# A gated scan with two f32-grade projections: b of the scan in PSUM, four slots for the gate, and x loaded by the tile

## What was changed

b gets no tile of its own any more: VectorE writes it over ph in PSUM, where the scan reads it. ph grows from two to four banks, taking the two banks that only the turned weights used (pw), and the turned weights and the small columns move to py and to ph's slots 2 and 3. z and a have four slots too, and a is made in place of 1 - z, so that the wait for the slot moves from GpSimd's gate to ScalarE's. ph of step s now waits for the scan of step s - 4, z for b of step s - 4, and 1 - z for the scan of step s - 4; pz keeps two banks. From group 3 on x is loaded one tile (256 KB) per step, each load in step s for tile s + 12 and with a semaphore of its own out of eight, instead of 1 MB in every fourth step.

```diff
--- before.py
+++ after.py
@@ -49,7 +49,7 @@
 
     LAG = 8
     EXTRA_BACK = range(54, 62)
-    H_SLOTS, BF_SLOTS, X_SLOTS, SCALE_SLOTS = 10, 12, 3, 12
+    H_SLOTS, BF_SLOTS, X_SLOTS, SCALE_SLOTS, GATE_SLOTS = 10, 12, 3, 12, 4
 
     def backs(s):
         done = max(0, s - LAG) + sum(e < s for e in EXTRA_BACK)
@@ -146,10 +146,8 @@
         x_lo = sb("x_lo", [P, 2, TT, KB, P], F16)
         x_q = sb("x_q", [P, 2, TT, KB, P], BF16)
 
-        z = sb("z", [P, 2, GT], F32)
-        one_minus_z = sb("one_minus_z", [P, 2, GT], F32)
-        a = sb("a", [P, 2, GT], F32)
-        b = sb("b", [P, 2, GT], F32)
+        z = sb("z", [P, GATE_SLOTS, GT], F32)
+        a = sb("a", [P, GATE_SLOTS, GT], F32)
         h_first = sb("h_first", [P, 2, GT], F32)
         y_bf = sb("y_bf", [P, 2, GT], BF16)
         y_biased = sb("y_biased", [P, 2, GT], BF16)
@@ -157,12 +155,13 @@
         out_sb = sb("out_sb", [P, 2, BLOCKS, P], F32)
 
         pz = ps("pz", [P, 2, TT, P], F32)
-        ph = ps("ph", [P, 2, TT, P], F32)
+
+        ph = ps("ph", [P, GATE_SLOTS, TT, P], F32)
         py = ps("py", [P, 2, TT, P], F32)
-        pw = ps("pw", [P, 2, KB, P], F32)
 
         tile_loaded = [sem(f"tile{i}_loaded") for i in range(2 * TT)]
-        x_loaded = [sem(f"x_loaded{i}") for i in range(X_SLOTS)]
+        third_loaded = sem("third_loaded")
+        x_loaded = [sem(f"x_loaded{i}") for i in range(2 * TT)]
         x_again_loaded = [sem(f"x_again_loaded{i}") for i in range(2)]
         last_again_loaded = [sem(f"last_again_loaded{i}") for i in range(2)]
         w_loaded = [[sem(f"w{w}_loaded{i}") for i in range(EB - 1)] for w in range(2)]
@@ -278,6 +277,13 @@
 
             return of[:, blocks, eb * BLOCK:(eb + 1) * BLOCK]
 
+        def w_bank(w, eb):
+
+            return ph[:, 2 + w] if eb == 1 else py[:, w]
+
+        def b_of(s, tiles=slice(0, TT)):
+            return flat(ph[:, s % GATE_SLOTS, tiles])
+
         def first_bank(t):
 
             return (pz, ph)[t % 2][:, 1]
@@ -318,11 +324,15 @@
                     eng.dma_start(wnat[quad_parts(quad), first:last, w], w_rows(w, quad)[:, first:last]).then_inc(
                         w_loaded[w][first], 16)
 
-            def load_group(g):
-                if g >= X_SLOTS:
-                    sp.wait_ge(xn_ready, (g - X_SLOTS + 1) * TT)
-                rows = x_in[g // CHUNKS, g % CHUNKS * GT:(g % CHUNKS + 1) * GT, :].rearrange("(t p) d -> p t d", p=P)
-                sp.dma_start(x[:, g % X_SLOTS], rows).then_inc(x_loaded[g % X_SLOTS], 16)
+            def load_third():
+                rows = x_in[2 // CHUNKS, 2 % CHUNKS * GT:(2 % CHUNKS + 1) * GT, :].rearrange("(t p) d -> p t d", p=P)
+                sp.dma_start(x[:, 2], rows).then_inc(third_loaded, 16)
+
+            def load_later(t):
+
+                sp.wait_ge(xn_ready, t - X_SLOTS * TT + 1 if t < 5 * TT else t - 2 * TT + 1)
+                rows = x_in[t // TT // CHUNKS, t % (TT * CHUNKS) * P:(t % (TT * CHUNKS) + 1) * P, :]
+                sp.dma_start(x_tile(t), rows).then_inc(x_loaded[t % (2 * TT)], 16)
 
             def turn_first(to, of, ready, half, turned):
                 tiles = HALVES[half]
@@ -380,7 +390,7 @@
             load_tile(6)
             load_tile(7)
             sp.dma_start(kern[:], kern_in.rearrange("(k p) e -> p k e", p=P)).then_inc(kern_loaded, 16)
-            load_group(2)
+            load_third()
             for s in range(STEPS):
 
                 for g in range(1, G):
@@ -403,8 +413,8 @@
                 for g in range(G):
                     if s == AGAIN_STEP[g]:
                         load_again(g)
-                if s % EB == 0 and s // EB + 3 < G:
-                    load_group(s // EB + 3)
+                if s + X_SLOTS * TT < TILES:
+                    load_later(s + X_SLOTS * TT)
             sp.wait_ge(out_ready, LAST)
             sp.wait_ge(out_half_ready[0], 1)
             store_last(sp, 0, range(QUADS))
@@ -477,9 +487,7 @@
 
             def gate(s):
                 pool.wait_ge(one_minus_z_ready, s + 1)
-                if s >= 2:
-                    pool.wait_ge(h_ready, s - 1)
-                nc.gpsimd.tensor_scalar(a[:, s % 2], one_minus_z[:, s % 2], 1.0, A_EPS,
+                nc.gpsimd.tensor_scalar(a[:, s % GATE_SLOTS], a[:, s % GATE_SLOTS], 1.0, A_EPS,
                                         ALU.mult, ALU.add).then_inc(a_ready, 1)
 
             def tile(t):
@@ -534,7 +542,7 @@
 
             def split_w(w, eb):
                 act.wait_ge(w_turned, 2 * eb + w + 1)
-                nc.scalar.activation(w_hi[:, w, :, eb * P:(eb + 1) * P], (pw, py)[eb % 2][:, w], ACT.Copy).then_inc(w_hi_ready, 1)
+                nc.scalar.activation(w_hi[:, w, :, eb * P:(eb + 1) * P], w_bank(w, eb), ACT.Copy).then_inc(w_hi_ready, 1)
 
             def high_part(t):
                 g, i = t // TT, t % TT
@@ -599,14 +607,14 @@
                 act.wait_ge(pz_done, s + 1)
                 if s == 0:
                     act.wait_ge(cols_ready, 1)
-                if s >= 2:
-                    act.wait_ge(b_ready, s - 1)
-                nc.scalar.activation(z[:, s % 2], flat(pz[:, s % 2]), ACT.Sigmoid, scale=unscale[:, 0, s % EB:s % EB + 1],
+                if s >= GATE_SLOTS:
+                    act.wait_ge(b_ready, s - GATE_SLOTS + 1)
+                nc.scalar.activation(z[:, s % GATE_SLOTS], flat(pz[:, s % 2]), ACT.Sigmoid, scale=unscale[:, 0, s % EB:s % EB + 1],
                                      bias=cols[:, s % EB:s % EB + 1]).then_inc(z_ready, 1)
                 act.wait_ge(z_ready, s + 1)
-                if s >= 2:
-                    act.wait_ge(a_ready, s - 1)
-                nc.scalar.activation(one_minus_z[:, s % 2], z[:, s % 2], ACT.Identity, scale=-1.0,
+                if s >= GATE_SLOTS:
+                    act.wait_ge(h_ready, s - GATE_SLOTS + 1)
+                nc.scalar.activation(a[:, s % GATE_SLOTS], z[:, s % GATE_SLOTS], ACT.Identity, scale=-1.0,
                                      bias=1.0).then_inc(one_minus_z_ready, 1)
 
             sum_rows(0, 0)
@@ -679,9 +687,10 @@
             def tile_stats(t):
                 if t < 2 * TT:
                     dve.wait_ge(tile_loaded[t], 16)
-                elif t % TT == 0:
-                    g = t // TT
-                    dve.wait_ge(x_loaded[g % X_SLOTS], ((g - 2) // X_SLOTS + 1) * 16)
+                elif t < 3 * TT:
+                    dve.wait_ge(third_loaded, 16)
+                else:
+                    dve.wait_ge(x_loaded[t % (2 * TT)], ((t - 3 * TT) // (2 * TT) + 1) * 16)
                 v.bn_stats(stats[:, t % 4], x_tile(t)).then_inc(stats_done, 1)
 
             def tile_moments(t):
@@ -713,7 +722,7 @@
             def split_w_lo(w, eb):
                 cut = slice(eb * P, (eb + 1) * P)
                 dve.wait_ge(w_hi_ready, 2 * eb + w + 1)
-                v.tensor_tensor(w_lo[:, w, :, cut], (pw, py)[eb % 2][:, w], w_hi[:, w, :, cut], ALU.subtract).then_inc(w_lo_ready, 1)
+                v.tensor_tensor(w_lo[:, w, :, cut], w_bank(w, eb), w_hi[:, w, :, cut], ALU.subtract).then_inc(w_lo_ready, 1)
 
             def scale_bh(eb):
                 dve.wait_ge(row_inv_ready, eb)
@@ -780,7 +789,7 @@
                 dve.wait_ge(z_ready, s + 1)
                 if s < EB:
                     dve.wait_ge(bh_ready, s + 1)
-                v.scalar_tensor_tensor(b[:, s % 2], flat(ph[:, s % 2]), bh_scaled[:, s % EB:s % EB + 1], z[:, s % 2],
+                v.scalar_tensor_tensor(b_of(s), b_of(s), bh_scaled[:, s % EB:s % EB + 1], z[:, s % GATE_SLOTS],
                                        ALU.add, ALU.mult).then_inc(b_ready, 1)
 
             def scan_from(s):
@@ -794,7 +803,7 @@
                 start = scan_from(s)
                 dve.wait_ge(a_ready, s + 1)
                 dve.wait_ge(b_ready, s + 1)
-                v.tensor_tensor_scan(h_of(s), a[:, s % 2], b[:, s % 2], start, ALU.mult, ALU.add).then_inc(h_ready, 1)
+                v.tensor_tensor_scan(h_of(s), a[:, s % GATE_SLOTS], b_of(s), start, ALU.mult, ALU.add).then_inc(h_ready, 1)
 
             def add_y(k):
                 dve.wait_ge(h_ready, k + 1)
@@ -819,11 +828,11 @@
                 for half, tiles in enumerate(HALVES):
                     tokens = slice(tiles.start * P, tiles.stop * P)
                     dve.wait_ge(ph_half_done, half + 1)
-                    v.scalar_tensor_tensor(b[:, s % 2, tokens], flat(ph[:, (s + half) % 2, tiles]),
-                                           bh_scaled[:, eb:eb + 1], z[:, s % 2, tokens],
+                    v.scalar_tensor_tensor(b_of(s + half, tiles), b_of(s + half, tiles),
+                                           bh_scaled[:, eb:eb + 1], z[:, s % GATE_SLOTS, tokens],
                                            ALU.add, ALU.mult).then_inc(b_half_ready, 1)
                     dve.wait_ge(b_half_ready, half + 1)
-                    v.tensor_tensor_scan(h_of(s)[:, tokens], a[:, s % 2, tokens], b[:, s % 2, tokens], start,
```

(28 more changed lines are left out.)

## The computation

```python
def _layernorm(x, axis=-1, eps=1e-05):
    m = jnp.mean(x, axis=axis, keepdims=True)
    v = jnp.var(x, axis=axis, keepdims=True)
    return (x - m) / jnp.sqrt(v + eps)
...
# x (4, 2048, 512) f32; Wz, Wh (512, 512) f32; kernel (512, 512) bf16
def _L0_attn_ref(x, Wz, bz, Wh, bh):
    z = jax.nn.sigmoid(jnp.einsum('btd,ed->bte', x, Wz) + bz)
    h_tilde = jnp.einsum('btd,ed->bte', x, Wh) + bh
    log_a = jnp.log(1.0 - z + 1e-08)
    b = z * h_tilde
    return _parallel_scan_affine(log_a, b)    # h_t = a_t * h_(t-1) + b_t along the tokens
...
def _L0_ffn_ref(x, kernel, input_scale, kernel_scale, bias):
    # x in bf16, scaled and rounded to float8_e4m3fn, as the kernel is;
    # product in f32, times both scales, to bf16, plus bias
...
xn = _layernorm(x, axis=-1)
x = x + _L0_attn_ref(xn, Wz, bz, Wh, bh) + _L0_ffn_ref(xn, kernel, input_scale, kernel_scale, bias)
```

## The kernel as it stood

| | |
|---|---|
| median of 3 runs | 420.22 us (420.05 to 420.33) |
| profiled execution: time, span | 419.17 us, 417.4 us |
| TensorE matmul busy | 397.3 us, 95% |
| VectorE, ScalarE, GpSimd busy | 85%, 80%, 79% |
| granted clock of TensorE, mean | 0.992 |
| queue that carries loads, stores and transposes | 76.56 MB, 89.8% of 16 engines |
| x in loads of 1 MB | 14 issues, median 6.3 us to landing |

### Its profile

One profiled execution on the slowest core, in us unless ns is written; L12 is line 12 of the kernel. 1 busy time (PEld: TensorE's weight loads), 2 busy tenths in 40 slices (PEclk: granted clock), 3 DMA queues, 4 the chain that ended last, 5 costly groups with the idle time before them and its releaser, 6 DMA issues.

```text
span 417.4 us, 6531 instructions
## 1 busy us (share of the span) xinstructions
PE 397.3 (95%) x1884; PEld 185.8 (45%) x1884; DVE 353.0 (85%) x510; ACT 333.4 (80%) x544; POOL 329.7 (79%) x405
## 2 busy tenths in 40 slices
PE   3999998999899999999999999999999999999991
PEld 2754443444344444444444444444444444444450
DVE  4887979999999999999878777877877779997985
ACT  3975799799788888878888888888788889997560
POOL 5587799999999999999988787878887786845642
PEclk9999999999999999999999999999999999999996
DMA  7947088667999999999999899999989999999844
GB/s 229 302 151 169 10 152 202 125 127 197 208 231 187 237 166 201 229 198 217 196 227 194 200 180 170 222 178 230 183 209 162 214 192 205 198 188 187 155 102 101
DMA packets 174260, 77.54 MB, mean 186 GB/s; under 512 B 98956, under 2 KB 165004, under 8 KB 174220
## 3 DMA queue, kind: packets, MB, share of 16 engines
q1 hardware_dynamic: 173136, 76.56, 89.8%
q10 hardware_dynamic: 1084, 0.53, 0.5%
HBM read 36.18 MB, written 16.78 MB: 127 GB/s over the span
## 4 chain that ended last, share of the span: by engine, by line
PE 73%; POOL 14%; DVE 5%; issue 3%; DMA 2%; ACT 1%; SPq 1%; POOLq 0%; DVEq 0%
PE py L974 11%; PE pz L962 10%; PE ph L962 10%; PE pz L957 10%; PE ph L957 10%; PE ph L956 10%; PE pz L956 10%; POOL xn L454 3%; POOL rstd L442 2%; POOL var_eps L437 2%; POOL a L482 2%; POOL minus_mean L439 1%; POOL kq L468 1%; POOL out_sb L475 1%; SPq L336 1%
## 5 line engine op out<-in xcount | busy, mean ns | idle before, releaser
L956 PE MATMUL ph<-x_hi,w_hi 128*128 128x512 f16 (+1 forms) x256 | 95.9, 376 | 1.9 <-DVE b L783 1.8
L956 PE MATMUL pz<-x_hi,w_hi 128*128 128x512 f16 x252 | 95.5, 379 | 1.3 <-DMA x_hi<-n_hi 0.9
L957 PE MATMUL ph<-x_hi,w_lo 128*128 128x512 f16 (+1 forms) x256 | 95.8, 376 | 0.0
L957 PE MATMUL pz<-x_hi,w_lo 128*128 128x512 f16 x252 | 95.5, 379 | 0.0
L475 POOL TENSOR_TENSOR out_sb<-out_sb,x_again 128x512 f32<-128x512 f32 x56 | 81.8, 1464 | 9.7 <-DMA x_again<-in_L_attn_x_dram 5.8
L604 ACT ACTIVATE z<-pz,cols,unscale 128x512 f32<-128x512 f32 x64 | 49.5, 773 | 40.1 <-PE pz L962 40.1
L454 POOL TENSOR_SCALAR xn<-x_ring,minus_mean,rstd 128x512 f32<-128x512 f32 x64 | 63.7, 996 | 7.0
L741 DVE TENSOR_TENSOR n_lo<-xn,n_hi 128x512 f16<-128x512 f32 x60 | 44.4, 740 | 29.0 <-ACT n_hi L546 28.3
L482 POOL TENSOR_SCALAR a<-one_minus_z 128x512 f32<-128x512 f32 x64 | 42.4, 662 | 33.2 <-ACT one_minus_z L609 30.5
L962 PE MATMUL pz<-x_lo,w_hi 128*128 128x512 f16 (+1 forms) x260 | 65.9, 376 | 0.6 <-DMA x_lo<-n_lo 0.6
L962 PE MATMUL ph<-x_lo,w_hi 128*128 128x512 f16 (+1 forms) x264 | 66.0, 373 | 0.0
(11 more groups left out here) (93 smaller groups left out, 541.6 us busy)
## 6 DMA issues: line engine op xcount, KB each, us to landing
x_ring<-in_L_attn_x_dram SPq DMA_DIRECT2D x14, 1024.0 KB, 6.3
x_again<-in_L_attn_x_dram SPq DMA_DIRECT2D x56, 256.0 KB, 4.8
out_dram<-out_sb SPq DMA_DIRECT2D x56, 256.0 KB, 4.8
x_ring<-in_L_attn_x_dram SPq DMA_DIRECT2D x16, 256.0 KB, 5.9
out_dram<-x_ring SPq DMA_DIRECT2D x4, 256.0 KB, 4.1
out_dram<-out_sb SPq DMA_DIRECT2D x6, 128.0 KB, 2.6
w_natural<-in_L_attn_Wz_dram SPq DMA_DIRECT2D x8, 64.0 KB, 3.8
w_natural<-in_L_attn_Wz_dram SPq DMA_DIRECT2D x4, 128.0 KB, 3.8
```

The costliest lines, as they stand in the source:

```text
L956: pe.matmul(dst, w_hi[:, w, kb, cut], x_hi[:, slot, tiles, kb], start=(kb == 0), stop=False)
L957: pe.matmul(dst, w_lo[:, w, kb, cut], x_hi[:, slot, tiles, kb], start=False, stop=False)
```

## A guess before measuring

It took TensorE as the limit between the first steps and the tail, VectorE a close second. It summed 420.2 - 1.8 + 0.7 - 0.3 = 418.4 us and said 418.6 us, range 416.9 to 420.9 us.

## On the chip

The kernel now needs 0.85% less time.

The changed kernel took 416.45 us in the median of four runs (415.86 to 417.06) against 420.13 us before: ratio 0.9915, 95% interval [0.9892, 0.9937], so 3.7 us or 0.85% faster. The traced executions took 417.04 us and 419.17 us. The traced one of after started its second step 1.08 us later than that of before (20.75 us against 19.67 us); over the eight traces of before, after and the experiments this moment lies between 19.65 and 20.87 us, so part of it may be the scatter of the start.

The account below looks back on a forecast made before the run.

Parts of the forecast that it names:

- I take their times as unchanged: On VectorE, b operation (733 ns) and scan (1630 ns on average) keep their times when one SBUF operand becomes PSUM.
- the rival that it named: Scan or b operation slower from PSUM: 0.3 us more per step, kernel about 422 us; chance 0.15 for slower.
- 0.73 us that VectorE had to spare: From 120 us on, VectorE has only 0.73 us spare in 20 us, some 0.22 us per step of 6.05 us.
- The 1.8 us for the wait for b: TensorE's wait for b, past its first wait for x: four gate slots remove it, minus 1.8 us.
- The 0.7 us given back: Near 100 us, TensorE waits longer for turned x, as VectorE and GpSimd are over 90% busy: plus 0.7 us.
- The 0.3 us for the loads: Loading x by tiles puts less ahead of a transpose: minus 0.3 us of 1.5 us of TensorE's waits for turned x.
- The tail: End of the kernel: a serial chain on VectorE, claimed to keep its length.

## Review

### Why the prediction had the direction right and the size wrong

The prediction said 418.6 us: 1.8 us won by four slots instead of two, 0.7 us given back as a longer wait for turned x, 0.3 us won by the loads, VectorE's operations and the tail unchanged. These terms give 420.2 - 1.8 + 0.7 - 0.3 = 418.8 us and not the 418.4 us that it adds them up to. The kernel took 416.45 us, 3.7 us under the 420.13 us before, where 1.6 us was forecast.

**The main cause is where the scan reads b.** Before, the scan read a and b both from SBUF, and it and GpSimd held each other up: the scan took up to 2.34 us and 1.63 us in the mean of its largest group, and GpSimd's untouched operations of the normalisation 996, 916 and 540 ns in the mean (xn, rstd, var_eps). With b in PSUM the scan took 1274 to 1280 ns in the mean of every group of full width, the three GpSimd operations 795, 562 and 191 ns, and GpSimd's busy time fell by 64.5 us (329.7 to 265.2 us). With the place of b changed, a lead of two steps and 1 MB loads as before, the kernel took 416.16 us against 419.71 us of the kernel before on the same chip (ratio 0.9916), the whole gain. The banks and the new tiles of z and a don't make it: two kernels with four slots and 1 MB loads that differ in the place of b alone had the ratios 0.9917 (PSUM) and 1.0021 (SBUF). By the Trainium skill, GPSIMD Engine Reference, § 1. Specifications, GpSimd shares its SBUF interfaces with VectorE and they contend where a VectorE instruction has two SBUF inputs; the fall of the scan from 1630 to 1280 ns agrees. So does hy, which still reads two SBUF tensors and took 893 ns after, against 753 ns before: part of the contention moved to it, as 36 of its 49 operations now begin while GpSimd works on xn (918 ns in the mean), where 3 did before. The place of the b operation's output was moved in the same step and was not tried apart. Its own time hardly changed (733 and 742 ns), and 26 of GpSimd's var_eps operations ran wholly under it in the kernel before and took 192 to 193 ns, their shortest, so the trace shows no fight over it.

**"I take their times as unchanged" is the step that failed.** The prediction put the b operation and the scan at no change when one SBUF operand becomes PSUM. It asked only what PSUM costs the scan, and the rival that it named was a slower scan; GpSimd was in neither. The scan's largest group fell from 1630 to 1280 ns, and with the scans GpSimd's busy time fell by 64.5 us. The trace of the kernel before held the sign (shortest, median and longest in ns):

```profile
L797 DVE TENSOR_TENSOR_SCAN w_natural<-a,w_natural,b x27: 1283/1311/2336, 62.8 to 402.4; 128x512 f32<-128x512 f32 x27
L437 POOL TENSOR_SCALAR var_eps<-moments x64: 192/193/1141, 4.8 to 356.8; 128x1 f32<-128x1 f32 x64
```

and the same two after:

```profile
L806 DVE TENSOR_TENSOR_SCAN w_natural<-a,w_natural,ph x27: 1279/1280/1282, 61.2 to 400.7; 128x512 f32<-128x512 f32 x27
L447 POOL TENSOR_SCALAR var_eps<-moments x64: 190/191/243, 5.0 to 354.9; 128x1 f32<-128x1 f32 x64
```

Means (1630 and 540 ns) so far above the shortest on two engines at once were the sign of a mutual wait here, and the prediction looked at the mean of one of them only. Its 0.73 us that VectorE had to spare in the 20 us from 120 us on held that wait too: without it VectorE was busy there for 16.39 us in place of 19.27 us. The 422 us of its slower scan are not reached from its own 418.6 us either: 20 steps of 0.08 us are 1.6 us, which make 420.2 us before the tail.

**The 1.8 us for the wait for b: nearly the right size, the wrong cause.** In starts of matmuls the stall was 2.3 us, and it did go. But it goes too with the old waits put back around b in PSUM (0.17 to 0.19 us left between 45 and 80 us). And with four slots and b in SBUF, 1 MB loads, it goes as well but the kernel is not faster: 420.66 us against 419.71 us (ratio 1.0021, [0.9999, 1.0044]): in its traced execution the stalls for turned x grow from 1.54 to 3.56 us (0.83 us at 85 us, 2.73 us near 109 us) and a lower clock behind the last costs 1.69 us more. So the lead of four steps brought nothing alone, and the term was booked to it. That the kernel got faster, as forecast, is in this part luck: the reason given for it doesn't carry the gain.

**The 0.7 us given back** rested on VectorE and GpSimd being over 90% busy near 100 us. That a longer wait for x comes in place of the wait for b holds where b is in SBUF, as the run just told shows. With b in PSUM they are less busy: GpSimd for 14.68 of the 20 us from 100 us on, before 18.18, VectorE for 18.30, before 19.32. The stall for turned x goes from 1.54 us down to 1.14 us with b in PSUM, a lead of two steps and 1 MB loads, and up to 1.94 us in the changed kernel. So 0.4 us did come back, but by way of the transposes' queue: in the chain that led to this stall GpSimd no longer stands, and before it were 4.40 us of issuing the high parts' transpose, a load, and 5.42 us until the low parts landed.

**The 0.3 us for the loads had the wrong sign.** Near 109 us they don't put less ahead of a transpose but one load between the transposes of the high and the low parts. In the changed kernel the stall near 109 us is 1.94 us, and 1.39 us with 1 MB loads put back, which the time does not resolve (ratios 0.9915 and 0.9917). In the kernel before, the loads alone cost 2.9 us (422.11 against 419.22 us, ratio 1.0061), in the traced execution half of it since the granted clock fell behind a stall of 2.8 us.

**The tail** was taken as unchanged and got shorter by 0.68 us (7.84 to 7.16 us). Its two half scans beside GpSimd took 1.26 and 0.95 us before and 0.76 us each after: chain that ended last, before,

```profile
407.71 1.26 DVE w_natural L826
409.00 0.50 DVE hy L831
...
410.37 0.95 DVE w_natural L826
```

and after:

```profile
406.10 0.76 DVE w_natural L835
406.88 0.50 DVE hy L840
...
408.25 0.76 DVE w_natural L835
```

**The sum of what was found**: in the traced executions 1.9 us of stalls of TensorE after 45 us (2.3 us for b, less 0.4 us for turned x) and 0.7 us of tail make 2.6 us. Up to 45 us nothing was won: the stalls there fell from 1.10 to 0.38 us, but the second step began 1.08 us later, so the changed kernel stood 0.4 us behind at 45 us. That leaves 2.2 us, the whole difference of the traced spans (417.4 and 415.2 us). The medians differ by more, 3.7 us, with an interval of 2.6 to 4.5 us (0.9892 to 0.9937). The traced execution of before was quicker than its four timed ones (419.17 us against 419.51 to 420.33 us), and that of after was among the slower of its own (417.04 us of 415.86 to 417.06 us). What the other executions lost or won beyond the traced ones no trace shows, so about 1.5 us of the 3.7 us stay unassigned.

### What to carry to other kernels

Before forecasting a move of an operand, compare the mean of an operation with its minimum, on VectorE and on GpSimd both: a mean far above the minimum on both was here the sign of a fight over SBUF that the move ended. A VectorE operation with two SBUF inputs is a candidate for having one of them left in PSUM, above all if it is long and GpSimd works beside it. Transfers in small pieces in a queue shared with transposes should be placed by what they stand in front of, not by their size.

### What the runs showed of the hardware

- With both scan inputs in SBUF the scan and GpSimd wait for each other: scans of 512 columns took from 1.28 to over 2.3 us, GpSimd's one-column var_eps from 0.19 to 1.14 us. Which of the two pays goes by who began first: scans that began inside GpSimd's out_sb took 2.00 us in the mean, and rstd operations that began under a scan 1.47 us instead of 0.55. With one scan input in PSUM no scan of the four such kernels took over 1.283 us.
- A stall of TensorE of 1.94 us (changed kernel) and of 2.09 us (b in PSUM, waits of two steps, loads by the tile) left the granted clock at 1.00 for 100 to 120 us. Stalls of 2.83 us (the kernel before with loads by the tile) and 2.73 us (four slots, b in SBUF, 1 MB loads) were followed by matmuls 0.43 us apart and a granted clock of 0.91 for that stretch, worth 1.45 and 1.69 us. By the Trainium skill, TensorE: Matmul & The Clock Gate, § Part 1: The HAM clock gate, the array has just two rates, 1.2 and 2.4 GHz; gaps of 0.43 and 0.22 us agree.
- Two slots more of lead did not pay where the engines that feed TensorE were the late ones (420.66 us against 419.71 us); they only moved the wait from b to x (0.7 us and, in one piece, 2.6 us of idle time), and the longer wait cost the clock as well.
